# Layer norm start, load order and one score tile of an attention and adapter kernel on 8 cores

## The edit

The query rows are loaded as two transfers with a semaphore each, and the load of the first query weight goes ahead of the first key rows. VectorE takes the query tiles' statistics and variances before anything else, and normalises these two tiles itself (`xq_norm`); ScalarE takes their root first and normalises only key rows. The three copies of the mask and the identity go from VectorE to GpSimd. The residual, bbase and bo loads of the last group move from step 0 to step 6, behind the loads of output weights at step 2. The score tile of 640 keys (t == TC) is laid out and multiplied as two halves of 320 keys, one in each of the two banks, where it was 512 and 128; the reduction and the exponential read it as two pieces of 320.

```diff
@@ -91,24 +91,25 @@
 LOAD_WQ_AT = (2, 8)
 LOAD_WK_AT = (13,)
 LOAD_WV_AT = (15,)
+LOAD_RESIDUAL_AT = 6
 LOAD_WO_AT = (15, 26, 26, 33)
 
 
 X_TURN_AT = (2, 2, 9, 9, 9, 9, 13, 13, 13, 16)
 FIRST_PROJ_AT = (4, 5, 10, 17)
 FIRST_V_AT = (16, 18)
-STATS_AT = (0, 0, 2, 2, 3, 4, 7, 7, 10, 10)
+STATS_AT = (2, 2, 3, 4, 7, 7, 10, 10)
 X_LOW_AT = (3, 3, 10, 10, 10, 11, 13, 14, 14, 17)
 FIRST_CROSS_AT = (6, 11, 12, 17)
 FIRST_V_LOW_AT = (22, 22)
-X_NORM_AT = (1, 1, 5, 5, 7, 7, 12, 13, 13, 13)
+X_NORM_AT = (5, 5, 7, 7, 12, 13, 13, 13)
 X_HIGH_AT = (2, 2, 10, 10, 10, 10, 14, 14, 14, 17)
 FIRST_HIGH_AT = (0, 2, 3, 10, 15, 23)
 FIRST_ROT_HIGH_AT = (10, 14, 16, 26)
 FIRST_V_HIGH_AT = (17, 17)
-VARIANCE_AT = (1, 5, 12)
-FIRST_ROOT_AT = (0, 5, 11)
-ROOT_AT = (1, 5, 12)
+VARIANCE_AT = (5, 12)
+FIRST_ROOT_AT = (5, 11)
+ROOT_AT = (5, 12)
 FIRST_LOW_AT = (2, 3, 6, 9, 15, 20)
 FIRST_ROTATE_AT = (7, 13, 13, 17)
 FIRST_ROT_LOW_AT = (12, 13, 13, 18)
...
@@ -330,6 +332,9 @@
         def score_row(t):
             if t < TC:
                 return scores[:, t % 2, 0:(t + 1) * P]
+            if t == TC:
+
+                return scores[:, :, 0:(TC + 1) * P // 2]
             return scores[:, :, :].rearrange("p a n -> p (a n)")[:, 0:(t + 1) * P]
 
         def blocks(c):
@@ -446,16 +451,17 @@
 
                 to = (n * 2 + TC) % ST * HID
                 sp.dma_start(prob[:, to:to + 2 * HID].rearrange("p (t n) -> p t n", t=2),
-                             rows(x[n * 2 * P:(n + 1) * 2 * P, :])).then_inc(x_in[n + 1], 16)
+                             rows(x[n * 2 * P:(n + 1) * 2 * P, :])).then_inc(x_in[n], 16)
 
             def load_table(n):
                 sp.dma_start(cos_sin[:, :, n * CH:(n + 1) * CH], tables[:, :, n * CH:(n + 1) * CH])\
                     .then_inc(table_in[n], 16)
 
-            sp.dma_start(wo_raw[:, :, :], rows(xq)).then_inc(x_in[0], 16)
+            for t in range(QT):
+                sp.dma_start(wo_raw[:, t, :], xq[t * P:(t + 1) * P, :]).then_inc(xq_in[t], 16)
             sp.dma_start(consts, masks[:, P:3 * P]).then_inc(const_in, 16)
+            load_wq(0)
             load_x(0)
-            load_wq(0)
             load_x(1)
             load_wk(0)
             load_wq(1)
@@ -485,7 +491,7 @@
                         load_wk(g + 2)
                     if s == LOAD_WV_AT[0] and g % 2 == 0 and g < GROUPS - 2:
                         load_wv(g // 2 + 2)
-                    if s == 0 and last:
+                    if s == LOAD_RESIDUAL_AT and last:
                         sp.wait_ge(proj_crossed, GROUPS * UNITS)
                         sp.dma_start(residual[:, 0:QT, :], rows(xq)).then_inc(residual_in, 16)
                         sp.dma_start(residual[:, QT, :], bbase.partition_broadcast(P))\
@@ -530,6 +536,12 @@
                     .then_inc(rot_lo, 1)
 
             pool.memset(eps[:, :], EPS).then_inc(eps_ready, 1)
+            pool.wait_ge(const_in, 16)
+            pool.tensor_copy(ident[:, :], consts[:, P:2 * P]).then_inc(const_ok, 1)
+            pool.tensor_copy(mask_b[:, :].rearrange("p (r i) -> p r i", r=RH),
+                             consts[:, 0:P].rearrange("p (i r) -> p r i", r=RH))\
+                .then_inc(const_ok, 1)
+            pool.tensor_copy(ident_b[:, :], consts[:, P:2 * P]).then_inc(const_ok, 1)
             first_low = {"q": low_q, "k": low_k, "v": low_v}
             for g in range(-1, GROUPS + 1):
                 for s in range(STEPS):
@@ -651,7 +663,10 @@
 
                     last = EARLY + min(t, ST - 2) if t >= TC else min(t, TC - 2)
                     act.wait_ge(p_turned, (g - 1) * NC + last + 1)
-                act.activation(prob_row(t), score_row(t), ACT.Exp, bias=row_max[:, t:t + 1],
+                to = prob_row(t)
+                if t == TC:
+                    to = to.rearrange("p (a n) -> p a n", a=2)
+                act.activation(to, score_row(t), ACT.Exp, bias=row_max[:, t:t + 1],
                                accum_out=row_sum[:, t:t + 1]).then_inc(exp_done, 1)
 
             def prob_high(c):
@@ -671,13 +686,14 @@
                     .then_inc(ctx_hi, 1)
 
             act.preload_act_table_set("natural_log_exp_and_others")
+            first_root(0)
             first_high = {"q": high_q, "k": high_k, "v": high_v}
             for g in range(-1, GROUPS + 1):
                 for s in range(STEPS):
                     for n in first(g, s, FIRST_ROOT_AT):
-                        first_root(n)
+                        first_root(n + 1)
                     for t in first(g, s, X_NORM_AT):
-                        x_norm(t)
+                        x_norm(QT + t)
                     for t in first(g, s, X_HIGH_AT):
                         x_high(t)
                     for k in first(g, s, FIRST_HIGH_AT):
@@ -784,7 +800,8 @@
             def highest(n):
                 g, t = divmod(n, ST)
                 dve.wait_ge(scored, n + 1)
-                dve.reduce_max(row_max[:, t:t + 1], score_row(t), AX.X, negate=True)\
+                dve.reduce_max(row_max[:, t:t + 1], score_row(t), AX.XY if t == TC else AX.X,
+                               negate=True)\
                     .then_inc(max_ready, 1)
 
             def norm(n):
@@ -843,8 +860,10 @@
                                       ALU.mult).then_inc(gated_ready, 1)
 
             def statistics(t):
-                if t % 2 == 0:
-                    dve.wait_ge(x_in[t // 2], 16)
+                if t < QT:
+                    dve.wait_ge(xq_in[t], 16)
+                elif t % 2 == 0:
+                    dve.wait_ge(x_in[t // 2 - 1], 16)
                 dve.bn_stats(stats[:, t, :], x_row(t)).then_inc(stats_ready, 1)
 
             steps = 0
@@ -876,21 +895,26 @@
                 dve.scalar_tensor_tensor(rstd[:, 3, of], moments[:, of, 0], -1.0, rstd[:, 4, of],
                                          ALU.mult, ALU.mult).then_inc(rstd_ready, 1)
 
+            def xq_norm(t):
+                dve.wait_ge(rstd_ready, 1)
+                dve.tensor_scalar(x_row(t), x_row(t), rstd[:, 4, t:t + 1], rstd[:, 3, t:t + 1],
+                                  ALU.mult, ALU.add).then_inc(xqn_ready, 1)
+
+            for t in range(QT):
+                statistics(t)
+            variances(0)
             for g in range(-1, GROUPS + 1):
                 for s in range(STEPS):
                     if s == 0 and g == -1:
-                        dve.wait_ge(const_in, 16)
-                        dve.tensor_copy(mask_b[:, :].rearrange("p (r i) -> p r i", r=RH),
-                                        consts[:, 0:P].rearrange("p (i r) -> p r i", r=RH))\
-                            .then_inc(const_ok, 1)
-                        dve.tensor_copy(ident[:, :], consts[:, P:2 * P]).then_inc(const_ok, 1)
-                        dve.tensor_copy(ident_b[:, :], consts[:, P:2 * P]).then_inc(const_ok, 1)
+                        root(0)
+                        for t in range(QT):
+                            xq_norm(t)
                     for t in first(g, s, STATS_AT):
-                        statistics(t)
+                        statistics(QT + t)
                     for n in first(g, s, VARIANCE_AT):
-                        variances(n)
+                        variances(n + 1)
                     for n in first(g, s, ROOT_AT):
-                        root(n)
+                        root(n + 1)
                     for t in first(g, s, X_LOW_AT):
                         x_low(t)
                     if s == 0 and g == 1:
...
@@ -1004,13 +1031,15 @@
 
                     pe.wait_ge(exp_done, n - 1 if 0 < t < TC else n)
                 row = score_row(t)
-                for at in range(0, (t + 1) * P, CH):
-                    n_keys = min(CH, (t + 1) * P - at)
+                n_keys = (TC + 1) * P // 2 if t == TC else min(CH, (t + 1) * P)
+                for at in range(0, (t + 1) * P, n_keys):
+                    n_keys = min(n_keys, (t + 1) * P - at)
                     diagonal = at + n_keys == (t + 1) * P
-                    mm = product(row[:, at:at + n_keys],
+                    mm = product(row[:, at // n_keys, :] if t == TC else row[:, at:at + n_keys],
                                  parts(qT[:, g % 2], slice(t * P, (t + 1) * P)),
                                  parts(kT[:, g % 2], slice(at, at + n_keys)), last=not diagonal)
-                mm = pe.matmul(row[:, t * P:(t + 1) * P], mask_b[:, :], ident_b[:, :],
+                last = row[:, 1, n_keys - P:n_keys] if t == TC else row[:, t * P:(t + 1) * P]
+                mm = pe.matmul(last, mask_b[:, :], ident_b[:, :],
                                start=False, stop=True)
                 mm.then_inc(scored, 1)
 
```

More of the change, by code:

```diff
@@ L272, in build @@
         bthr_ok = sem("bthr_ok")
-        x_in = [sem(f"x_in{n}") for n in range(XT // 2)]
+        xq_in = [sem(f"xq_in{t}") for t in range(QT)]
+        x_in = [sem(f"x_in{n}") for n in range(TC)]
         stats_ready = sem("stats_ready")
@@ L280, in build @@
         rstd_ready = sem("rstd_ready")
```

(7 more changed lines are left out.)

## The computation

```python
# x: (2, 1024, 512); 32 heads in 8 groups, D = 128; Wq (512, 4096), Wk, Wv (512, 1024), Wo (4096, 512)
xn = (x - mean(x)) / sqrt(var(x) + 1e-5)
q, k = rope(xn @ Wq + bq), rope(xn @ Wk + bk)      # per head; each k, v serves 4 query heads
v = xn @ Wv + bv
scores = where(causal, q @ k.T / sqrt(128), min)
attn = (softmax(scores) @ v) @ Wo + bo
base = xn @ W_base.T + b_base
weights = relu(softmax(xn @ W_gate.T) - sigmoid(xn @ W_thr.T + b_thr) / 8); weights /= sum(weights) or 1
moe = einsum('ner,ne,eor->no', einsum('nd,erd->ner', xn, A), weights, B) * 2
out = x + attn + base + moe
```

## Baseline

| what | before |
|---|---|
| time, median of 3 runs | 389.85 us (388.47 to 389.96) |
| the profiled execution's own time | 390.15 us |
| span of its slowest core (core 2), and of all | 388.2 us (381.9 to 388.2) |
| busy: TensorE, VectorE, GpSimd, ScalarE | 354.3, 269.2, 196.6, 186.8 us |
| chain that ended last | TensorE 81%, VectorE 7%, DMA 5%, ScalarE 3% |
| its piece "DMA wo_raw<-in_wo" from 325.79 us | 10.24 us |
| output weight, 256 KB, issue to landing, median of 28 | 3.9 us |
| issue of the residual rows, bbase and bo by SyncE | 324.38, 324.82, 325.31 us |

### Profiler output for the unedited kernel

One profiled execution on the slowest core, in us unless ns is written; L12 is line 12 of the kernel. 1 busy time (PEld: TensorE's weight loads), 2 busy tenths in 40 slices (PEclk: granted clock), 3 DMA queues, 4 the chain that ended last, 5 costly groups with the idle time before them and its releaser, 6 DMA issues.

```text
span 388.2 us, 5962 instructions; the slowest of 8 cores (381.9 to 388.2 us)
## 1 busy us (share of the span) xinstructions
PE 354.3 (91%) x2176; PEld 312.0 (80%) x2176; DVE 269.2 (69%) x515; ACT 186.8 (48%) x369; POOL 196.6 (51%) x134
## 2 busy tenths in 40 slices
PE   0566999979999999999999999999999999598996
PEld 0564998769988989888989898989889988487785
DVE  2687268877886787668776877687777885356652
ACT  1564325653463445455635545644554544444550
POOL 0634546754475528653656357635744377221570
PEclk9997789999999999999999999999999998879999
DMA  6953102041401221150322031503121304702011
GB/s 192 309 164 81 49 9 89 21 135 27 110 3 60 76 75 38 43 147 7 103 55 84 0 110 27 164 0 108 30 70 41 110 4 97 145 0 84 0 54 56
DMA packets 12541, 28.86 MB, mean 74 GB/s; under 512 B 1504, under 2 KB 1632, under 8 KB 12512
## 3 DMA queue, kind: packets, MB, share of 16 engines
q1 hardware_dynamic: 12512, 28.47, 26.1%
HBM read 27.94 MB, written 0.52 MB: 73 GB/s over the span
## 4 chain that ended last, share of the span: by engine, by line
PE 81%; DVE 7%; DMA 5%; ACT 3%; issue 1%; SPq 1%; ACTq 0%; DVEq 0%
PE ring L943 35%; PE attended L943 12%; PE scores L943 12%; PE summed_out L943 12%; PE ring L1025 8%; DMA wo_raw<-in_wo 3%; DVE crossed L773 2%; DMA wq_raw<-in_wq 2%; DVE rot L770 1%; PE scores L1013 1%; ACT prob L654 1%; ACT prob L625 1%; DVE xnT L738 1%; DVE prob L795 1%; DVE stats L848 1%
## 5 line engine op out<-in xcount | busy, mean ns | idle before, releaser
L654 ACT ACTIVATE prob<-scores,row_max 128x128 f32<-128x128 f32 (+3 forms) x64 | 47.3, 740 | 77.7 <-DVE row_max L787 77.7
L801 DVE TENSOR_TENSOR probT<-ring,probT 128x512 fp32r<-128x512 f32 (+1 forms) x80 | 49.8, 631 | 31.5 <-ACT probT L573 31.4
L943 PE MATMUL scores<-kT,qT 128*128 128x512 f32 (+3 forms) x288 | 66.4, 362 | 5.1 <-ACT prob L654 4.9
L943 PE MATMUL attended<-probT,v 128*128 128x512 f32 (+3 forms) x288 | 63.1, 356 | 1.2 <-DVE probT L801 1.1
L506 POOL TENSOR_TENSOR wo_parts<-wo_raw,wo_parts 128x512 fp32r<-128x512 f32 x28 | 39.7, 1419 | 43.4 <-ACT wo_parts L573 43.4
L573 ACT ACTIVATE probT<-ring 128x512 fp32r<-128x512 f32 (+1 forms) x80 | 43.6, 552 | 37.5 <-PE ring L1025 36.2
L943 PEld LDWEIGHTS scores<-kT,qT 128*128 128x128 f32 x288 | 49.6, 196 | 11.7 <-ACT prob L654 5.7
L506 POOL TENSOR_TENSOR wq_parts<-wq_raw,wq_parts 128x1024 fp32r<-128x1024 f32 x16 | 38.4, 2401 | 40.0 <-ACT wq_parts L573 40.0
L523 POOL TENSOR_TENSOR rot<-rot,crossed 128x512 f32<-128x512 f32 x31 | 40.0, 1289 | 34.9 <-DVE crossed L773 34.9
L943 PEld LDWEIGHTS attended<-probT,v 128*128 128x128 f32 x288 | 47.5, 192 | 8.1 <-DVE probT L801 1.8
L943 PEld LDWEIGHTS ring<-wv_parts,xnT 128*128 128x128 f32 x384 | 50.2, 199 | 2.2 <-DVE crossed L773 1.0
(11 more groups left out here) (97 smaller groups left out, 422.2 us busy)
## 6 DMA issues: line engine op xcount, KB each, us to landing
wq_raw<-in_wq SPq DMA_DIRECT2D x15, 512.0 KB, 4.7
wo_raw<-in_wo SPq DMA_DIRECT2D x28, 256.0 KB, 3.9
prob<-in_x SPq DMA_DIRECT2D x4, 512.0 KB, 11.3
wk_raw<-in_wk SPq DMA_DIRECT2D x8, 256.0 KB, 5.1
wv_raw<-in_wv SPq DMA_DIRECT2D x4, 512.0 KB, 4.7
cos_sin<-in_tables SPq DMA_DIRECT2D x2, 512.0 KB, 13.4
wq_raw<-in_wbase SPq DMA_DIRECT2D x2, 512.0 KB, 6.9
wq_raw<-in_wo SPq DMA_DIRECT2D x2, 512.0 KB, 3.3
```

Source lines behind the costliest of these rows:

```text
L654: act.activation(prob_row(t), score_row(t), ACT.Exp, bias=row_max[:, t:t + 1], accum_out=row_sum[:, t:t + 1]).then_inc(exp_done, 1)
L801: dve.tensor_tensor(probT[:, c % PARTS, LO, 0:n], bank("pt", c)[:, 0:n], probT[:, c % PARTS, HI, 0:n].bitcast(f32), ALU.subtract)\
L943: mm = pe.matmul(to, lhs[a], rhs[b], start=first and n == 0, stop=last and n == 2)
```

## Measured

The kernel now needs 2.6% less time.

The change took the time from 389.16 us (median of 4 runs, 387.92 to 389.96) to 379.10 us (4 runs, 378.55 to 379.14). The ratio is 0.9741, 95% interval 0.9709 to 0.9773: 10.1 us less, against a forecast of 9.5 less and 380.3. In some executions the cores of one die run at a lower granted clock and the kernel takes some per cent longer; the medians and ratios here leave these out.

A forecast was written before the change was run, and what follows sets the result against it. TensorE was taken as the limit over most of the span, 81% of the chain of waits. Gains where it stands still, 7 + 2 + 0.5 = 9.5 us, gave 380.3 us, range 376 to 385.

The forecast's parts named there:

- the place and the queue: Start of the last group: an output weight's load sits in SyncE's queue behind residual rows and two broadcasts, taking 10.24 us.
- that term: Start of the last group: with residual loads behind the weights', TensorE's standstill and low clock both go, about 7 us.
- the idle: Start of the last group: TensorE stands still 4.55 us for exponentials, after ScalarE's 5.06 us wait for an output weight.
- The clock term: Last group, 340 to 345 us: TensorE mostly at 1.2 GHz after standing still, an estimated 2.4 us more.
- The start: First projection: query rows normalised by about 10.7, split near 13, projection 2.5 to 3 us earlier; 2 us kept.
- The tile of two halves: 640-key score tile, six matmuls in 1.14 us: equal halves save perhaps 0.1 us in each of eight groups, 0.5 in all.
- The other side: Residual transfers collide with next weight loads, which wait 10 us; key rows' delay eats the start: about 392 us; slower 0.02.

The follow-up runs named there:

- the start alone: Kernel after with the residual loads back at step 0 and the old 512 and 128 key tile: 389.70 us against 390.77 before, ratio 0.9975.

## Review

### Why the prediction was right, and which terms of it were off

**The main cause.** The residual loads of the last group stood in SyncE's queue ahead of an output weight that ScalarE needed, and TensorE waited behind ScalarE. Moving those loads alone behind the weights took the time from 390.35 to 381.53 us, 8.8 us of about 10. What was slow in them was neither SyncE's wait (kept in place with the loads moved: 381.59 us) nor the residual rows themselves (kept ahead of the weight: 381.65). It was the two broadcast loads, in which 128 partitions read one 2 KB row: kept ahead of the weight by themselves they left 389.18 us, and with the same loads reading 128 distinct rows, all three still ahead of the weight, the kernel took 384.73 against 391.37. The prediction had named the place and the queue, and had put it down to the residual rows and the broadcasts together.

**The size of that term.** It was forecast as 7 us: 4.55 us in which TensorE stood idle on core 2, and an estimated 2.4 for the clock behind it. Take the stretch from the start of the last 1,024-key row maximum ahead of the last group to that group's 384-key scores, and the rest of the span behind it. In the median of the cores the first fell from 13.9 us (12.0 to 15.1) to 9.2 and the second from 48.6 to 46.6, with the loads moved alone. The slowest core before (core 2) had 14.8 and 49.1: 5.6 and 2.5 us, so 8.1. The time follows the slowest core, and the late weight also set the cores apart: their spans went from 381.9 to 388.2 us before, and from 377.9 to 379.8 with the loads moved.

The term that was mis-sized is the idle, by about 1.0 us on core 2. That core's TensorE ran at a granted clock of 0.81 from 324 to 330 us, so its work ahead of the wait ended later, at 334.6 us, and left less of the wait to be seen as idle. The end of the wait was set by the weight's landing and not by that clock. Core 4 shows it: its granted clock was 1.00 there, it sat idle for 5.75 us where core 2 sat idle for 4.55, and its stretch was no shorter: 15.1 us against 14.8. From the profile before, core 2 and then core 4:

```profile
324.00:330.00 6.00, 6.00 (x34) 5.42 (x34) 3.14 (x6) 2.41 (x5) 4.50 (x3) 0.81 0.66 119
```

```profile
324.00:330.00 6.00, 6.00 (x45) 5.49 (x44) 2.86 (x5) 2.48 (x6) 2.75 (x2) 1.00 1.01 147
333.85 0.63 ACT L573 ACTIVATE wo_parts<-wo_raw 128x512 fp32r<-128x512 f32 x1 [6.13 <-DMA wo_raw<-in_wo]
336.94 1.33 PE L943 MATMUL scores<-kT,qT 128*128 128x384 f32 x3 [5.75 <-ACT prob L654]
```

In the windows the number before the last two is the granted clock. The clock term behind the idle held: 2.0 us in the median, 2.5 on core 2. TensorE had stood still from 334.6 to 339.15 us and ran at 0.50, the 1.2 GHz level, in the windows from 338 to 344; after the change the granted clock is 1.00 on every core from 324 to 345 us.

The weight landed right behind the loads ahead of it. The Trainium skill, in DMA: Bandwidth & Descriptors, section "Queues, rings and completion order", states that each DMA engine consumes its descriptors in ring order; the trace agrees, with 10.24 us from the weight's issue at 325.79 us to its landing behind bo's, which took 9.7 us from 325.31.

**The start.** It was forecast that VectorE would be done with the query rows by 10.7 us, that they would be split near 13, that the projection would start 2.5 to 3 us earlier, and that 2 us of it would last. On the slowest core after (core 7) the rows were normalised by 8.04, much earlier. But their low parts were done only at 14.3: the first high part was ready at about 11.2, and VectorE began on the low one at 13.06, since its stream put three key tiles' statistics before it, and those began only at 10.96, after 2.92 us of waiting for rows that now come behind wq. That is the step that failed: it counted the query rows' chain by itself and not the order of VectorE's stream. The projection therefore started at 13.9 us in the median of the cores against 16.0, 2.1 us earlier and not 2.5 to 3; the last key rows' normalising 1.3 us earlier (32.5 against 33.8); group 0's scores 1.6 us earlier (48.2 against 49.8). By the time of the kernel the start alone gave 1.0 us (0.3 to 1.7), with the broadcasts still in the way. The 2 us were a little too many.

**The tile of two halves.** Forecast 0.1 us in each group, 0.5 in all; measured 0.11 us in each, 0.7 to 0.8 over seven groups by the stages. The time with the tile alone fell by 0.4% (0.2 to 0.6), an interval that holds those 0.7 to 0.8 us.

**The sum.** The stages of the medians, before against after: 1.6 us at the start, 1.7 in the middle (0.7 to 0.8 of it the tile; the rest lies in how many cores took the longer of two lengths, 1.4 us apart, that kernels with the old tile show as well, and in cores 0 to 3 of the profile before, which took longer than either), 4.7 up to the 384-key scores, 2.1 behind them: 10.1 us, as the time shows too. The forecast's 7 + 2 + 0.5 = 9.5 came close in part by luck: the largest term was too small and the start's a little too large.

**The other side.** It was feared that the moved loads would make the next weights late in their turn, at 392 us. They do move slowly in their new place (bo lands 9.3 us after its issue), but after the change no wait of ScalarE for a load shows behind them on any core. The longest in the kernels with the loads moved is 0.8 us, for the last output weights, on one core with SyncE's wait left in place. Every core has the same 9.2 us.

### What to carry to other kernels

A load that nobody waits for can still be the critical one, by what stands behind it in its queue: look for a transfer whose time from issue to landing is far above its group's median, and read what was issued just ahead of it. Place a broadcast of one short row where nothing urgent follows, or read it from distinct rows; here 512 KB written by broadcasts ahead of the weight left the kernel at 389.18 us, and 512 KB of rows in their place at 381.65. And when an engine's job is made ready earlier, check what its consumer's stream holds ahead of it, as VectorE's statistics held the query rows here.

### What the runs showed of the hardware

- A row of 2 KB read once for each of 128 partitions moved at 36 to 101 GB/s with the DMA engines' busy share at 0.89 to 1.18 (core 0, the broadcasts alone ahead of the weight); with distinct source rows the queue moved 326 to 333 GB/s with 0.97 to 1.03 (core 5). It varies by core: behind the same broadcasts ScalarE waited 0.3 us on one core, whose DMA engines moved 226 GB/s, and 6.1 on another. That is seen and not explained; whether the reads of several cores meet was not tried.
- A VectorE instruction of 4 elements a partition can take 2 us. In the timeline of core 7 after, the root of the first key rows waits out a subtraction of GpSimd:

```profile
16.05 2.38 POOL L512 TENSOR_TENSOR wo_parts<-wv_raw,wo_parts 128x1024 fp32r<-128x1024 f32 x1 [0.51 <-ACT wo_parts L585]
16.19 0.20 ACT L631 ACTIVATE rstd<-rstd 128x4 f32<-128x4 f32 x1
16.43 2.02 DVE L889 TENSOR_TENSOR rstd<-rstd 128x4 f32<-128x4 f32 x1 [1.07 <-ACT rstd L631]
18.49 0.16 DVE L890 SCALAR_TENSOR_TENSOR rstd<-moments,rstd 128x4 f32<-128x4 f32 x1
```

Both end within 0.02 us of each other (18.43 and 18.45), and the instruction behind it, on the same 4 elements, takes 0.16. The kernel before had the same, 1.83 us. The Trainium skill, in SBUF — State Buffer, section "Who interferes with whom", states that a VectorE instruction with two SBUF inputs contends with a GpSimd one that reads SBUF, for a port that is held as an exclusive lock; the trace agrees, with 2.02 us against 0.16. No run here took the GpSimd subtraction away.
